# Order of work in a four-layer attention kernel: query sets, the launch's statistics, and products on rounded weights

## The chip, the cores and the metric

The kernel runs on one Trainium2 chip, on 8 cores at once. Four cores hold one image each (of two), and each of the four finishes a quarter of the tokens of the last layer. The metric is the device time of the slowest core in microseconds, as the median of several runs. The engines of a core are TensorE (PE in the profile, with its weight loads as PEld), VectorE (DVE), ScalarE (ACT), GpSimd (POOL) and the queue that issues most transfers (SP).

## The reference

Input is a float32 tensor of 2 x 32 x 32 tokens with 768 channels. Each of four layers adds an attention of the group-normalised tokens to them:

```python
x = x + _L0_conv_ref(_gn(x), ...)   # 7x7 neighbourhood attention, 12 query heads, 4 key/value heads
x = x + _L1_conv_ref(_gn(x), ...)   # dense attention, 12 heads, relative positions
x = x + _L2_conv_ref(_gn(x), ...)   # dense attention, 12 heads
x = x + _L3_conv_ref(_gn(x), ...)   # dense attention, 12 heads, relative positions

def _gn(v, G=32, eps=1e-5):
    g = v.reshape(B_, H_, W_, G, C_ // G)
    m = jnp.mean(g, axis=(1, 2, 4), keepdims=True)
    s = jnp.var(g, axis=(1, 2, 4), keepdims=True)
    return ((g - m) / jnp.sqrt(s + eps)).reshape(v.shape)

# the core of a dense layer
attn = jnp.einsum('bqc,bkc->bqk', q * scale, k)   # + relative terms in layers 1 and 3
attn = jax.nn.softmax(attn, axis=-1)
out = jnp.einsum('bqk,bkc->bqc', attn, v)
return out @ proj_w.T + proj_b
```

## The kernel before, in words

Channels lie on the 128 partitions in six chunks `c`, tokens along the columns, so a layer's activations are six tiles of 128 x 1024. Float32 precision is kept by splitting: a value is rounded to a format that TensorE multiplies in one pass (the high half, by ScalarE), and the rest is taken by a subtraction (the low half, by VectorE or GpSimd). A product of weights and activations is then three matmuls: high by high, high weights by low activations, low weights by high activations. In `weights_by_x` these are lines 597, 598 and 599, for one chunk and 512 tokens, so a half of a projection block is 18 matmuls.

Weights come in blocks of 128 output channels. `blocks(layer)` gives their order, and they alternate between two buffers `wraw`, `whigh` and `wlow`. A block is loaded by the SP queue, which waits until the low half of the block two before it was made. ScalarE rounds it (`split_high`, line 1058), GpSimd takes the low half (`split_low`, line 1619). Semaphores `w_high0/1` and `w_low0/1` tell TensorE of each.

Layers 0, 1 and 2 make q, k and v for all tokens. `first_products` does the first two q blocks in step with the normalisation, `q_products` the four others in halves `i` of 512 tokens; i = 4 is the first half of the third block. Layer 3 makes k and v for all tokens and q for the core's own 256 tokens (`own_q_products`, lines 670 to 672, 18 matmuls of 256 columns for a block).

The attention is a loop over steps `s`, one tile of 128 queries of one head each. At a step TensorE makes part of the next pair's k or v (`fill`), the scores of tile s (lines 833 to 841), and the values of an earlier tile (line 901). VectorE takes the negative maximum (line 1505), ScalarE the exponential (line 1231), VectorE the reciprocal of the sum (1510), GpSimd scales (1663), VectorE transposes blocks (1529). The queries go in as sets of 2 tiles (4 in layer 0), split again in two: `sa` (high) by ScalarE at line 1184 (`set_high`; in layer 0 by GpSimd at line 1642) and `sl` (low) by GpSimd at line 1656 (`set_low`). On GpSimd's queue the set of a step stands behind the scaling of the tile before. A pair of heads takes 16 steps in layers 1 and 2; ScalarE has bank reads of `fill` at five of them, and makes a set in each even step. Layer 3 has four steps for a pair.

A normalisation takes statistics by VectorE (line 1291, two for each chunk), for three chunks at a time a small chain between VectorE and TensorE (`norm`, stages 0 to 5: mean of the groups, variance, and the constants `rstd` and `nshift`), and then for each chunk a rounded copy by ScalarE (`norm_high`, line 1049), a plain one by VectorE (`plain`, 1337) and the difference (`rest`, 1343), for which the first product waits. In the launch the chunks arrive one by one.

Of the kernel before, what the change touches and what calls it, by code (L numbers as in the profile page):

```python
# [8 lines left out]
ACT = mybir.ActivationFunctionType  # L9
AX = mybir.AxisListType  # L10

P = 128
# [229 lines left out]
def build(nc, xT_in, wq_in, wk_in, wv_in, wo_in, params_in, rel_in, rel_own_in,  # L242
          onehot_in, mask_in, ident_in, ind_in, indT_in, own_in, x_mid, out):
    with ExitStack() as ctx:
# [312 lines left out]
        def _(pe):  # L557
# [33 lines left out]
            def unit(u):  # L591
# [9 lines left out]
                def high_is_ready(what, n):  # L601
                    place = u.place(what, n)
                    pe.wait_ge(S[f"w_high{place % 2}"], u.at(f"w_high{place % 2}", place // 2 + 1))

                def split_is_ready(what, n):
# [35 lines left out]
                def q_products():  # L641
                    for n in range(2, PAIRS):
                        slot = split_is_ready("q", n)
                        for h in range(2):
                            i = 2 * n + h
                            pe.wait_ge(S["q_act"], u.at("q_act", i - 3))
                            pe.wait_ge(S["q_dve"], u.at("q_dve", i - 3))
                            for c in range(CH):
                                mm = weights_by_x(scb[:, i % 4, :], slot, c, h)
                            mm.then_inc(S["q_ps"], 1)  # L650
# [7 lines left out]
                def own_q_products():  # L658
                    pe.wait_ge(S["picked"], u.at("picked", QUARTERS + 3))
                    for n in range(PAIRS):  # L660
                        slot = split_is_ready("q", n)
                        if n in (2, 3):
# [5 lines left out]
                        for c in range(CH):  # L668
                            w_high, w_low = whigh[:, slot, c, :], wlow[:, slot, c, :]
                            pe.matmul(psum, w_high, own_high[:, c, :], start=(c == 0), stop=False)  # L670
                            pe.matmul(psum, w_high, own_low[:, c, :], start=False, stop=False)
                            mm = pe.matmul(psum, w_low, own_high[:, c, :], start=False, stop=(c == CH - 1))
                        mm.then_inc(S["q_ps"], 1)
# [360 lines left out]
        def _(act):  # L1034
# [32 lines left out]
            def unit(u):  # L1067
# [36 lines left out]
                def v_round(n, g, bank):  # L1104
                    act.wait_ge(S["v_ps"], u.at("v_ps", n * 2 + g + 1))
                    behind = 3 if kind == 2 else 2
                    if n >= behind and g == 0:
                        act.wait_ge(S["value_ps"], u.at("value_ps", 2 * (n - behind + 1) * HT[kind] // VALUE_STEP[kind]))
                    act.activation(value_half(kind, n, g), bank.rearrange("p (a b) -> p a b", a=2),  # L1109
                                   ACT.Copy).then_inc(S["v_done"], 1)  # L1110

                def first_keys(h):
                    for e in range(2):
                        k_read(0, h, e, first_key_bank(kind, h))
# [25 lines left out]
                else:  # L1140
# [5 lines left out]
                    for r in range(rows):  # L1146
# [29 lines left out]
                if kind == 2:  # L1176
                    act.wait_ge(S["q_dve"], u.at("q_dve", PAIRS))

                def set_high(k):
                    if k >= SET_RING[kind]:  # L1180
                        act.wait_ge(S["score_ps"], u.at("score_ps", (k - SET_RING[kind] + 1) * PARTS[kind]))
                    wide = PARTS[kind] * P
                    part = k * PARTS[kind] % HT[kind] * P
                    act.activation(set_of(kind, k, 0),  # L1184
                                   heads[:, head_at(kind, k * PARTS[kind] // HT[kind]), part:part + wide],
                                   ACT.Copy).then_inc(S["s_high"], 1)

# [55 lines left out]

                for k in range(SET_RING[kind] if kind else 0):
                    set_high(k)
                for s in range(u.last_steps() + 1):
                    for i in u.outs_of(s - 1):
                        out_read(i)
                    fill(s)
                    if kind < 2 and s in PAIR_STEP[kind]:  # L1250
                        pair_high(PAIR_STEP[kind][s])
                    if kind < 2 and s in PART_STEP[kind]:
                        pair_high(*PART_STEP[kind][s])
                    if kind and u.set_at(s) is not None:
                        set_high(u.set_at(s))
                    if kind == 0 and 0 <= s - TURN[kind] < u.tiles:
# [32 lines left out]
        def _(dve):  # L1289
# [325 lines left out]
        def _(pool):  # L1615
# [9 lines left out]
            def unit(u):  # L1625
# [11 lines left out]
                def set_high(k):  # L1637
                    if k >= SET_RING[kind]:
                        pool.wait_ge(S["score_ps"], u.at("score_ps", (k - SET_RING[kind] + 1) * PARTS[kind]))
                    wide = PARTS[kind] * P  # L1640
                    part = k * PARTS[kind] % HT[kind] * P
# [4 lines left out]
                if kind == 0:  # L1646
                    pool.wait_ge(S["mask_in"], u.at("mask_in", 16 * PAIRS))
                    pool.wait_ge(S["q_act"], u.at("q_act", 2 * PAIRS))
                    pool.wait_ge(S["q_dve"], u.at("q_dve", 2 * PAIRS))

# [134 lines left out]
```

## Time and profile before

| | us |
|---|---|
| median of 3 runs (lowest to highest) | 1485.88 (1483.43 to 1487.94) |
| profiled execution, its time | 1485.71 |
| its span, slowest core | 1483.6 |
| span of the eight cores | 1476.0 to 1483.6 |
| TensorE busy | 1383.5 |
| VectorE busy | 953.1 |
| ScalarE busy | 730.0 |
| GpSimd busy | 574.0 |

Layer 0 lasts to about 310 us of the span, layer 1 to 813, layer 2 to 1259, and layer 3 to the end. A row of the timeline gives the start, the duration, the engine, the line and the operation, and in brackets how long its engine had been idle before it and what ended that.

### The profile page before, as it was taken

The page shows a single profiled execution, that of the slowest core. Times are in us where ns is not written, and L with a number is a line of the kernel's source. Part 1 is how long each engine was busy: PE and PEld are TensorE (multiplying, and loading weights), DVE is VectorE, ACT ScalarE, POOL GpSimd, SP SyncE. Part 2 cuts the span into 40 slices and gives each one's busy share as a digit, 9 for nine tenths or more (in the row PEclk, how much of TensorE's full clock was granted, in tenths as well). Part 3 has the DMA queues.
Part 4 walks back from the last instruction along what each step waited for, and adds up shares of the span by engine and source line. Part 5 has one row for each costly group of instructions (what it writes and reads, how often), then busy time and mean ns, then how long its engine had stood idle before and what let it go on. Part 6 is the DMA issues. An engine that isn't in the chain of part 4 may idle for free.

```text
span 1483.6 us, 20447 instructions; the slowest of 8 cores (1476.0 to 1483.6 us)
## 1 busy us (share of the span) xinstructions
PE 1383.5 (93%) x7356; PEld 989.5 (67%) x7356; DVE 953.1 (64%) x1458; ACT 730.0 (49%) x1350; POOL 574.0 (39%) x554
## 2 busy tenths in 40 slices
PE   4999889999999999999899999999998799899997
PEld 3777667876666666665567775665665467678775
DVE  5335586543386877768936448888889937554563
ACT  2347786235864545555512456555556513444441
POOL 1246584211154444444511235445455511323330
PEclk9999999999999999999999999999999999989999
DMA  4510001521047666677773117777777761323535
GB/s 132 138 43 2 1 1 43 183 80 33 22 114 164 162 147 161 147 160 169 167 203 117 43 43 167 171 173 181 171 174 179 172 177 47 97 95 86 125 75 131
DMA packets 62675, 174.20 MB, mean 117 GB/s; under 512 B 16880, under 2 KB 17904, under 8 KB 62448
## 3 DMA queue, kind: packets, MB, share of 16 engines
q1 hardware_dynamic: 59424, 165.30, 45.5%
q10 hardware_dynamic: 3152, 7.61, 1.3%
q8 instruction: 59, 0.97, 0.3%
q14 instruction: 40, 0.33, 0.1%
HBM read 52.51 MB, written 7.08 MB: 40 GB/s over the span
## 4 chain that ended last, share of the span: by engine, by line
PE 73%; DVE 12%; POOL 3%; issue 3%; ACT 3%; SPq 3%; DMA 3%; DVEq 0%; ACTq 0%; POOLq 0%
PE scb L930 10%; PE pvb L901 5%; DVE negmax L1505 4%; PE scb L597 4%; PE ptb L901 4%; PE pjb L597 4%; PE scb L836 4%; PE scb L598 4%; PE scb L599 4%; PE pjb L598 3%; PE pjb L599 3%; PE ptb L597 3%; DVE turns L1529 3%; PE scb L840 3%; PE scb L841 3%
## 5 line engine op out<-in xcount | busy, mean ns | idle before, releaser
L1663 POOL TENSOR_SCALAR probs<-probs,rinv 128x1024 f32<-128x1024 f32 (+2 forms) x312 | 299.7, 962 | 444.2 <-DVE rinv L1510 443.8
L1231 ACT ACTIVATE probs<-scb,negmax 128x1024 f32<-128x1024 f32 (+2 forms) x300 | 281.1, 937 | 311.6 <-DVE negmax L1505 309.3
L1505 DVE TENSOR_REDUCE negmax<-scb 128x1 f32<-128x1024 f32 (+2 forms) x300 | 298.3, 994 | 182.7 <-PE scb L841 88.2
L1619 POOL TENSOR_TENSOR wlow<-wraw,whigh 128x768 fp32r<-128x768 f32 x82 | 151.8, 1853 | 407.8 <-ACT whigh L1058 407.7
L1529 DVE STREAM_TRANSPOSE turns<-probs 128x1024 f32<-128x1024 f32 x216 | 265.0, 1227 | 2.6 <-DMA ring<-turns 1.1
L597 PE MATMUL scb<-xh,whigh 128*128 128x512 f32 x282 | 113.6, 403 | 7.2 <-POOL wlow L1619 3.7
L836 PE MATMUL scb<-ma,sa 128*128 128x512 f32 (+2 forms) x248 | 103.2, 416 | 13.1 <-POOL sl L1656 10.7
L1058 ACT ACTIVATE whigh<-wraw 128x768 fp32r<-128x768 f32 x82 | 68.8, 840 | 91.5 <-PE scb L930 37.6
L598 PE MATMUL scb<-xl,whigh 128*128 128x512 f32 x282 | 110.8, 393 | 0.0
L599 PE MATMUL scb<-xh,wlow 128*128 128x512 f32 x282 | 110.5, 392 | 0.0
L901 PE MATMUL ptb<-ring,vals 128*64 128x256 f32 x768 | 105.5, 398 | 4.9 <-DMA ring<-turns 4.9
L901 PE MATMUL pvb<-ring,vals 128*64 128x256 f32 x768 | 103.5, 391 | 1.2 <-DMA ring<-turns 1.2
L1656 POOL TENSOR_TENSOR sl<-x,sa 128x256 fp32r<-128x256 f32 (+1 forms) x116 | 94.1, 812 | 25.2 <-ACT sa L1184 24.5
L597 PE MATMUL pjb<-xh,whigh 128*128 128x512 f32 x228 | 98.0, 430 | 4.4 <-ACT vals L1109 2.5
L833 PE MATMUL scb<-ma,sa 128*128 128x512 f32 x192 | 81.3, 423 | 15.1 <-POOL sl L1656 13.8
L598 PE MATMUL pjb<-xl,whigh 128*128 128x512 f32 x228 | 89.9, 394 | 0.0
L599 PE MATMUL pjb<-xh,wlow 128*128 128x512 f32 x228 | 89.7, 393 | 0.0
L840 PE MATMUL scb<-ma,sl 128*128 128x512 f32 x216 | 85.7, 397 | 0.0
L841 PE MATMUL scb<-ml,sa 128*128 128x512 f32 x216 | 85.3, 395 | 0.0
L901 PEld LDWEIGHTS ptb<-ring,vals 128*64 128x64 f32 x768 | 48.0, 138 | 53.4 <-issue 32.5
L1425 DVE TENSOR_SCALAR x<-scb,bq 64x512 f32<-64x512 f32 (+1 forms) x42 | 29.8, 717 | 79.6 <-PE scb L599 59.8
L901 PEld LDWEIGHTS pvb<-ring,vals 128*64 128x64 f32 x768 | 46.9, 136 | 49.2 <-issue 32.6
(196 smaller groups left out, 2786.7 us busy)
## 6 DMA issues: line engine op xcount, KB each, us to landing
ring<-turns SPq DMA_DIRECT2D x864, 128.0 KB, 2.4
wraw<-wq_in SPq DMA_DIRECT2D x24, 384.0 KB, 4.1
wraw<-wk_in SPq DMA_DIRECT2D x20, 384.0 KB, 3.3
wraw<-wv_in SPq DMA_DIRECT2D x20, 384.0 KB, 3.2
wraw<-wo_in SPq DMA_DIRECT2D x18, 384.0 KB, 3.4
x_mid<-x ACTq DMA_DIRECT2D x12, 512.0 KB, 5.6
probs<-x_mid SPq DMA_DIRECT2D x12, 512.0 KB, 4.0
x<-xT_in SPq DMA_DIRECT2D x6, 512.0 KB, 10.4
```

The lines of the kernel that those rows point to most:

```text
L597: pe.matmul(bank, w_high, xh[:, c, cols], start=(c == 0), stop=False)
L598: pe.matmul(bank, w_high, xl[:, c, cols], start=False, stop=False)
L599: return pe.matmul(bank, w_low, xh[:, c, cols], start=False, stop=(c == CH - 1))
L836: pe.matmul(psum, q_high, ma[:, kv % 3, keys], start=True, stop=False)
L840: pe.matmul(psum, q_low, ma[:, kv % 3, keys], start=False, stop=False)
L901: mm = pe.matmul(value_bank(1, group)[side * D:(side + 1) * D, 0, cols], value_tile(1, head // 2, kt, head % 2), key_tile(half, kt), start ...
L930: mm = pe.matmul(bank, w_low if part == 2 else w_high, (out_low if part == 1 else out_high)(i)[:, cols], start=(first and part == parts[0] ...
L1231: act.activation(prob_of(kind, g, t), score_of(kind, g, t), ACT.Exp, bias=negmax[:, g % COLS:g % COLS + 1], accum_out=rsum[:, g % COLS:g % ...
L1505: dve.tensor_reduce(negmax[:, g % COLS:g % COLS + 1], score_of(kind, g, t), AX.X, ALU.max, negate=True).then_inc(S["max_done"], 1)
L1529: dve.transpose(flipped_tile(g), prob_of(kind, g, g % HT[kind])).then_inc(S["flipped"], 1)
L1619: pool.tensor_tensor(wlow[:, slot], wraw[:, slot], whigh[:, slot].bitcast(F32), ALU.subtract) \
L1663: pool.tensor_scalar(prob, prob, rinv[:, g % COLS:g % COLS + 1], 1.0, ALU.mult, ALU.mult) \
```

## The change

Four things are done.

1. In `q_products` the first half of the third block waits for the rounded weights alone, runs its twelve matmuls with them, and then waits for the low half and runs the six others. In `own_q_products` every block does so.
2. ScalarE's `set_high` in the loop stands ahead of `fill` and `pair_high` of the same step (layers 1 to 3). In layer 2 the first two sets stand ahead of the first keys; in layers 1 and 3 they stay where they were.
3. In layer 0, GpSimd's first three sets wait for the reads of their own heads' q each, and the fourth for all, in place of one wait for all ahead of the first.
4. In the launch, VectorE takes the chain of the first normalisation as far as its inputs allow before the statistics of chunks 3 to 5: stages 0 to 2, statistics of chunk 3 around stage 3, stages 4 and 5, and then chunks 4 and 5.

```diff
                 def q_products():
                     for n in range(2, PAIRS):
-                        slot = split_is_ready("q", n)
+                        slot = high_is_ready("q", n)
+                        if n > 2:
+                            split_is_ready("q", n)
...
+                            if i == 4:
+                                for c in range(CH):
+                                    pe.matmul(scb[:, 0, :], whigh[:, slot, c, :], xh[:, c, 0:HALF], start=(c == 0), stop=False)
+                                    pe.matmul(scb[:, 0, :], whigh[:, slot, c, :], xl[:, c, 0:HALF], start=False, stop=False)
+                                split_is_ready("q", n)
+                                for c in range(CH):
+                                    mm = pe.matmul(scb[:, 0, :], wlow[:, slot, c, :], xh[:, c, 0:HALF], start=False,
+                                                   stop=(c == CH - 1))
+                                mm.then_inc(S["q_ps"], 1)
+                                continue
...
+                    if BARE[u.layer]:
+                        act.wait_ge(S["q_dve"], u.at("q_dve", 2 * PAIRS))
+                        for k in range(SET_RING[kind]):
+                            set_high(k)
...
-                for k in range(SET_RING[kind] if kind else 0):
+                for k in range(SET_RING[kind] if REL[u.layer] else 0):
                     set_high(k)
                 for s in range(u.last_steps() + 1):
                     for i in u.outs_of(s - 1):
                         out_read(i)
+                    if kind and u.set_at(s) is not None:
+                        set_high(u.set_at(s))
                     fill(s)
...
-                    if kind and u.set_at(s) is not None:
-                        set_high(u.set_at(s))
...
             norm(first, 0, 0)
+            norm(first, 0, 1)
+            norm(first, 0, 2)
             stats_in(3, 0)
-            norm(first, 0, 1)
+            norm(first, 0, 3)
             stats_in(3, 1)
-            stats_in(4, 0)
-            norm(first, 0, 2)
-            stats_in(4, 1)
-            norm(first, 0, 3)
-            stats_in(5, 0)
             norm(first, 0, 4)
-            stats_in(5, 1)
             norm(first, 0, 5)
+            for c in (4, 5):
+                for h in range(2):
+                    stats_in(c, h)
...
+                    if k < SET_RING[kind]:
+                        pair = head_at(0, k * PARTS[0] // HT[0]) // 2
+                        pool.wait_ge(S["q_act"], u.at("q_act", 2 * (pair + 1)))
+                        pool.wait_ge(S["q_dve"], u.at("q_dve", 2 * (pair + 1)))
```

On TensorE, a q block of layer 3 (`high` and `low` are the halves of the own tokens) reads before:

```order
L672 MATMUL scb<-high,wlow 128x256
L670 MATMUL scb<-high,whigh 128x256 [waits w_low0]
L671 MATMUL scb<-low,whigh 128x256
L672 MATMUL scb<-high,wlow 128x256
...
L672 MATMUL scb<-high,wlow 128x256
L670 MATMUL scb<-high,whigh 128x256 [waits k_low,w_low1]
```

And now:

```order
L683 MATMUL scb<-high,whigh 128x256 [waits w_high0]
L684 MATMUL scb<-low,whigh 128x256
...
L683 MATMUL scb<-high,whigh 128x256
L684 MATMUL scb<-low,whigh 128x256
L687 MATMUL scb<-high,wlow 128x256 [waits w_low0]
L687 MATMUL scb<-high,wlow 128x256 x5
L683 MATMUL scb<-high,whigh 128x256 [waits k_low,w_high1]
```

The six matmuls on the low weights moved to the end of the block, and the wait for them with them.

On VectorE, after the sums of the first three chunks in the launch (`bst` statistics, `gsum` to `nshift` the chain), before:

```order
L1291 BN_STATS bst<-x 128x6 [waits x_in3,gn_dve]
L1309 TENSOR_SCALAR gsum<-ptb 32x1 [waits gn_pe]
L1291 BN_STATS bst<-x 128x6 [waits gn_dve]
L1291 BN_STATS bst<-x 128x6 [waits x_in4]
L1313 COPY cmean<-ptb 128x3 [waits gn_pe]
...
L1316 TENSOR_TENSOR dev<-dev,mv 128x3 [waits gn_dve]
L1291 BN_STATS bst<-x 128x6 [waits gn_dve]
L1319 TENSOR_SCALAR gsum<-ptb 32x1 [waits gn_pe]
L1291 BN_STATS bst<-x 128x6 [waits x_in5,gn_dve]
L1323 TENSOR_SCALAR var<-ptb 128x3 [waits gn_pe]
L1291 BN_STATS bst<-x 128x6 [waits gn_dve]
L1327 RECIPROCAL rstd<-root 128x3 [waits gn_act]
```

And now:

```order
L1328 TENSOR_SCALAR gsum<-ptb 32x1 [waits gn_pe,gn_dve]
L1332 COPY cmean<-ptb 128x3 [waits gn_pe,gn_dve]
...
L1335 TENSOR_TENSOR dev<-dev,mv 128x3 [waits gn_dve]
L1310 BN_STATS bst<-x 128x6 [waits x_in3,gn_dve]
L1338 TENSOR_SCALAR gsum<-ptb 32x1 [waits gn_pe]
L1310 BN_STATS bst<-x 128x6 [waits gn_dve]
L1342 TENSOR_SCALAR var<-ptb 128x3 [waits gn_pe]
L1346 RECIPROCAL rstd<-root 128x3 [waits gn_act,gn_dve]
...
L1351 SCALAR_TENSOR_TENSOR nshift<-cmean,rstd 128x3 [waits gn_dve]
L1310 BN_STATS bst<-x 128x6 [waits x_in4,gn_dve]
L1310 BN_STATS bst<-x 128x6
L1310 BN_STATS bst<-x 128x6 [waits x_in5]
```

The four statistics of chunks 4 and 5 moved from among the chain to behind it.

On ScalarE, from the last q reads of layer 2 into its first steps (`ma` keys, `vt` and `vals` values, `sa` sets), before:

```order
L1058 ACTIVATE whigh<-wraw 128x768 [waits q_ps,w_in1]
L1094 ACTIVATE ma<-ptb,par 64x512 [waits k_ps] x4
...
L1109 ACTIVATE vals<-ptb 128x512 [waits v_ps] x2
L1184 ACTIVATE sa<-x 128x256 [waits q_dve]
L1184 ACTIVATE sa<-x 128x256
...
L1101 ACTIVATE vt<-pjb,par 128x512 [waits vt_ps]
L1184 ACTIVATE sa<-x 128x256 [waits score_ps]
L1231 ACTIVATE probs,rsum<-scb,negmax 128x1024 [waits max_done]
```

And now:

```order
L1073 ACTIVATE whigh<-wraw 128x768 [waits q_ps,w_in1]
L1132 ACTIVATE sa<-x 128x256 [waits q_dve]
L1132 ACTIVATE sa<-x 128x256
L1109 ACTIVATE ma<-ptb,par 64x512 [waits k_ps] x4
...
L1124 ACTIVATE vals<-ptb 128x512 [waits v_ps] x2
...
L1132 ACTIVATE sa<-x 128x256 [waits score_ps]
L1116 ACTIVATE vt<-pjb,par 128x512 [waits vt_ps]
L1250 ACTIVATE probs,rsum<-scb,negmax 128x1024 [waits max_done]
```

The first two sets moved ahead of the keys, and each set of the loop ahead of the read in its step. GpSimd's instructions stand in the same order as before in all four layers.

## Rows read from the trace of the kernel before

**Rows 1.** The page, busy time, share of span and instructions of TensorE and others:

```profile
PE 1383.5 (93%) x7356; PEld 989.5 (67%) x7356; DVE 953.1 (64%) x1458; ACT 730.0 (49%) x1350; POOL 574.0 (39%) x554
```

**Rows 2.** Timeline, third q block of layers 0, 1, 2: TensorE, and ScalarE's rounding:

```profile
47.02 0.50 PE L597 MATMUL scb<-xh,whigh 128*128 128x512 f32 x1 [0.81 <-POOL wlow L1619]
316.65 0.83 ACT L1058 ACTIVATE whigh<-wraw 128x768 fp32r<-128x768 f32 x1
319.45 0.50 PE L597 MATMUL scb<-xh,whigh 128*128 128x512 f32 x1 [0.70 <-POOL wlow L1619]
820.88 0.83 ACT L1058 ACTIVATE whigh<-wraw 128x768 fp32r<-128x768 f32 x1
823.65 0.50 PE L597 MATMUL scb<-xh,whigh 128*128 128x512 f32 x1 [2.17 <-POOL wlow L1619]
```

**Rows 3.** Timeline, the last two q blocks of layer 3:

```profile
1293.78 0.28 PE L671 MATMUL scb<-low,whigh 128*128 128x256 f32 x1
1293.90 0.28 PE L672 MATMUL scb<-high,wlow 128*128 128x256 f32 x1
1294.36 0.84 ACT L1058 ACTIVATE whigh<-wraw 128x768 fp32r<-128x768 f32 x1 [2.02 <-DMA wraw<-wq_in]
1297.14 0.38 PE L670 MATMUL scb<-high,whigh 128*128 128x256 f32 x1 [2.97 <-POOL wlow L1619]
1300.90 1.04 PE L692 MATMUL ptb<-ident,x 128*128 128x128 f32 x8
```

**Rows 4.** The chain that ended last, start and length, same stretch:

```profile
1289.39 4.95 DMA wraw<-wq_in
```

**Rows 5.** Stretches of TensorE: us, busy and count, granted clock, DMA share, GB/s:

```profile
1297.00:1301.00 4.00, 3.86 (x19) 0.57 0.56 148
```

**Rows 6.** Timeline of the launch, all engines:

```profile
15.01 0.69 DVE L1291 BATCH_NORM_STATS2 bst<-x 128x6 f32<-128x512 f32 x1 [3.07 <-DMA x<-xT_in]
15.80 1.43 PE L574 MATMUL ptb<-gsum,indT 32*128 32x1 f32 x6 [3.26 <-DVE gsum L1309]
22.31 2.38 ACT L1049 ACTIVATE xh<-x,nshift,rstd 128x1024 fp32r<-128x1024 f32 x2 [1.59 <-DVE nshift L1332]
22.70 0.81 DVE L1337 TENSOR_SCALAR probs<-x,rstd,nshift 128x1024 f32<-128x1024 f32 x1
25.50 1.83 POOL L1619 TENSOR_TENSOR wlow<-wraw,whigh 128x768 fp32r<-128x768 f32 x1 [10.30 <-ACT whigh L1058]
25.70 0.76 PE L597 MATMUL scb<-xh,whigh 128*128 128x512 f32 x1 [0.64 <-DVE xl L1343]
```

**Rows 7.** Timeline, the normalisation ahead of layer 1, VectorE and GpSimd:

```profile
282.87 2.47 DVE L1337 TENSOR_SCALAR vt<-x,rstd,nshift 128x1024 f32<-128x1024 f32 x1
282.94 1.85 POOL L1619 TENSOR_TENSOR wlow<-wraw,whigh 128x768 fp32r<-128x768 f32 x1 [9.28 <-ACT whigh L1058]
```

**Rows 8.** Waits of TensorE: for whom, us in total, times, longest:

```profile
PE scb L833 <- POOL sl L1656: 13.8, 10, 2.7
PE scb L836 <- POOL sl L1656: 10.7, 11, 3.2
```

**Rows 9.** The page, costliest groups: GpSimd's low parts of sets:

```profile
L1656 POOL TENSOR_TENSOR sl<-x,sa 128x256 fp32r<-128x256 f32 (+1 forms) x116 | 94.1, 812 | 25.2 <-ACT sa L1184 24.5
```

**Rows 10.** Timeline, layer 2: a key read, and the set used at 976.50:

```profile
951.90 1.39 ACT L1094 ACTIVATE ma<-pjb,par 64x512 fp32r<-64x512 f32 x2
955.30 1.53 DVE L1435 SCALAR_TENSOR_TENSOR ma<-pjb,par,ma 64x512 fp32r<-64x512 f32 x2
971.27 0.41 ACT L1184 ACTIVATE sa<-x 128x256 fp32r<-128x256 f32 x1
974.64 1.12 POOL L1663 TENSOR_SCALAR probs<-probs,rinv 128x1024 f32<-128x1024 f32 x1 [3.64 <-DVE rinv L1510]
975.73 0.72 POOL L1656 TENSOR_TENSOR sl<-x,sa 128x256 fp32r<-128x256 f32 x1
976.50 0.50 PE L833 MATMUL scb<-ma,sa 128*128 128x512 f32 x1 [1.15 <-POOL sl L1656]
```

More of the change, by code:

```diff
@@ L603, in high_is_ready @@
                     pe.wait_ge(S[f"w_high{place % 2}"], u.at(f"w_high{place % 2}", place // 2 + 1))
+                    return place % 2
                 def split_is_ready(what, n):
@@ L660, in own_q_products @@
                     for n in range(PAIRS):
-                        slot = split_is_ready("q", n)
+                        slot = high_is_ready("q", n)
                         if n in (2, 3):
@@ L668, in own_q_products @@
                         for c in range(CH):
-                            w_high, w_low = whigh[:, slot, c, :], wlow[:, slot, c, :]
+                            w_high = whigh[:, slot, c, :]
                             pe.matmul(psum, w_high, own_high[:, c, :], start=(c == 0), stop=False)
                             pe.matmul(psum, w_high, own_low[:, c, :], start=False, stop=False)
-                            mm = pe.matmul(psum, w_low, own_high[:, c, :], start=False, stop=(c == CH - 1))
+                        split_is_ready("q", n)
+                        for c in range(CH):
+                            mm = pe.matmul(psum, wlow[:, slot, c, :], own_high[:, c, :], start=False, stop=(c == CH - 1))
                         mm.then_inc(S["q_ps"], 1)
@@ L1110, in v_round, with set_high @@
                                    ACT.Copy).then_inc(S["v_done"], 1)
+                def set_high(k):
+                    if k >= SET_RING[kind]:
+                        act.wait_ge(S["score_ps"], u.at("score_ps", (k - SET_RING[kind] + 1) * PARTS[kind]))
+                    wide = PARTS[kind] * P
+                    part = k * PARTS[kind] % HT[kind] * P
+                    act.activation(set_of(kind, k, 0),
+                                   heads[:, head_at(kind, k * PARTS[kind] // HT[kind]), part:part + wide],
+                                   ACT.Copy).then_inc(S["s_high"], 1)
                 def first_keys(h):
@@ L1177, in unit @@
                     act.wait_ge(S["q_dve"], u.at("q_dve", PAIRS))
[L1179 to L1186, printed above, removed]
                 def out_read(i):
@@ L1639, in set_high @@
                         pool.wait_ge(S["score_ps"], u.at("score_ps", (k - SET_RING[kind] + 1) * PARTS[kind]))
+                    if k < SET_RING[kind]:
+                        pair = head_at(0, k * PARTS[0] // HT[0]) // 2
+                        pool.wait_ge(S["q_act"], u.at("q_act", 2 * (pair + 1)))
+                        pool.wait_ge(S["q_dve"], u.at("q_dve", 2 * (pair + 1)))
+                    elif k == SET_RING[kind]:
+                        pool.wait_ge(S["q_act"], u.at("q_act", 2 * PAIRS))
+                        pool.wait_ge(S["q_dve"], u.at("q_dve", 2 * PAIRS))
                     wide = PARTS[kind] * P
@@ L1647, in unit @@
                     pool.wait_ge(S["mask_in"], u.at("mask_in", 16 * PAIRS))
-                    pool.wait_ge(S["q_act"], u.at("q_act", 2 * PAIRS))
-                    pool.wait_ge(S["q_dve"], u.at("q_dve", 2 * PAIRS))
                 def set_low(k):
```

## The prediction, made before the change was run

> **What bounds the kernel now.** I read the page's busy times first: TensorE works 1383.5 us of a span of 1483.6 [rows 1], so only its 100 us of idle time can be won, plus what it runs at its lower clock. Then I read the waits of TensorE, line by line, and walked its timeline for every gap above 0.3 us. The gaps that this edit can touch are of four sorts: the wait for the low half of a weight block at the third q block of layers 0, 1 and 2 [rows 2]; the same wait at the q blocks of layer 3 [rows 3]; the start of the launch, where nothing is multiplied before 25.7 us [rows 6]; and the wait for the low part of a query set, the largest sum of all, 13.8 and 10.7 us over 21 waits [rows 8]. The reader is to see for each which engine came last, and what that engine had waited for itself. Rows outside these places are shifted as a whole: the steady loops are paced by TensorE and VectorE against each other, so time won ahead of a loop stays won.
>
> **Third q block, layers 0 to 2.** Before, TensorE waited for both halves of the block: 0.81, 0.70 and 2.17 us [rows 2]. Now it waits for the rounded half alone, runs twelve matmuls on it, and only then needs the low half. In layer 1 ScalarE has rounded by 316.65 + 0.83 = 317.48, and TensorE came free at 319.45 - 0.70 = 318.75, so all 0.70 goes; layer 0 has the same order of events, and I take 0.78 of 0.81. In layer 2 the rounding ends at 820.88 + 0.83 = 821.71, and TensorE was free at 823.65 - 2.17 = 821.48: a wait of about 0.3 stays, 1.85 goes. The low half comes 1.9 us after the rounded one. A matmul of 256 columns starts 0.12 after the one before it [rows 3], one of 512 so some 0.23, and twelve last 2.7: the low half is there in time. The next blocks have slack, since 36 matmuls (8.2 us) cover 0.84 + 1.83 of splitting. Sum: **-3.3 us**; bounds 0 (something else refills the gap) and -3.7 (the whole gaps).
>
> **q blocks of layer 3.** Six blocks of 18 matmuls of 256 columns. Here the weights arrive in a chain that TensorE isn't part of: GpSimd finishes a low half, its buffer is loaded again, ScalarE rounds it, GpSimd makes the next low half. The load that started at 1289.39 took 4.95 us [rows 4], the rounding ran 1294.36 to 1295.20, and TensorE started the last block at 1297.14 after 2.97 us of waiting [rows 3]. None of these times depends on the order of the matmuls, so the low half still comes at 1297.1. What changes is that twelve of the 18 are nearly done by then. The last block took from 1297.14 to 1300.90, 3.76 us, 0.21 a matmul where 0.12 is usual [rows 3], at a mean granted clock of 0.57, so mostly at 1.2 GHz of the two levels 1.2 and 2.4 [rows 5]; the engine had been idle before it. New: start 1295.25, and idle again before that, by about 2.8 us, so I take the lower clock again. Twelve by 0.21 end at 1297.8, six more at 1299.0: **-1.9 us**. At the full clock six matmuls of 0.12 behind 1297.14 end at 1297.9: bound -3.0. The other bound is -1.4: if the low clock reaches into the transposes behind the block, their 1024 columns cost 0.5 more (0.12 for 256 at the full clock). What is next behind them (the relative position rows) waits for reads that follow TensorE, and moves with it.
>
> **The launch.** VectorE took the sums of the third statistics chunk and then sat in the queue position of chunk 3, which waits for its data until 15.01, before it scaled the group mean. TensorE lost 3.26 us to that [rows 6]. Now the mean is scaled at about 12.6, the deviation is ready at 15.05, chunk 3's two statistics (0.69 a piece by its record, 0.65 apart) fill the waits for the second gather (0.6, to 15.7) and spread (1.43 by [rows 6] and handovers, to 17.4), and ScalarE's root and VectorE's seven small operations of 0.2 each end near 18.9: ScalarE starts the first normalised chunk at 19.1 in place of 22.31. But VectorE must still take four statistics (2.6) and three sums of them (0.39) before its first own normalised chunk. That one starts at 22.0 in place of 22.70 [rows 6]. If nothing collides, the first product starts 0.7 earlier.
>
> Something does collide. ScalarE rounds the second weight block after two chunks, 25.50 - 22.31 = 3.19 us after its start GpSimd begins the low half [rows 6]. From 19.1 this makes 22.3, in the middle of VectorE's first normalised chunk (22.0 to 22.8) where before it fell behind all of this work. The same meeting is in the profile at layer 1: GpSimd starts at 282.94, when VectorE's first chunk ends, and VectorE's second chunk is recorded with 2.47 us where it takes 0.81 [rows 7]. That costs 1.66. So the first product starts 3.0 us after 22.0 as before, plus 1.66, less 0.15 for a small operation that now hides in it: 26.5 in place of 25.70, +0.8. Before, GpSimd's low half began only at 25.50, and what it held up on VectorE lay behind TensorE's first matmuls, so that this is gone now is worth nothing. The first matmuls run at twice the usual spacing, and if their speed rises at the same moment as before, half of the delay comes back. I take **+0.6 us**, bounds -0.7 (no collision) and +1.3 (GpSimd gets in ahead of the first chunk too).
>
> The Trainium skill, "SBUF — State Buffer", section "SBUF: two separate sides", says that VectorE and GpSimd share one pair of SBUF ports, held as a lock for a whole instruction, so that the later of the two stands still. By that rule the launch ends 0.8 late, without it 0.7 early; row 282.87 agrees with the rule.
>
> **Query sets, ScalarE.** In layers 1 to 3 ScalarE now rounds a set ahead of the bank reads of the same step, and in layer 2 the first two sets ahead of the first keys. I cost this at **0**. GpSimd's idle time ahead of the low parts that a rounding by ScalarE ended is 24.5 us [rows 9], and its timeline has all of it in layer 3, where TensorE never waits 0.3 us for a set after the first. In layers 1 and 2 GpSimd never waits for ScalarE there. The wait at 976.50 shows what it does wait for: the rounded set was there at 971.27 + 0.41 = 971.68, and GpSimd began the low part only at 975.73, because its queue had a scaling first, which waited for VectorE's reciprocal until 974.64 [rows 10]. An earlier rounding only waits longer. In layer 2 the first low parts stand behind a weight block on GpSimd's queue, as before. The reads are put back by 0.41: the key read that ran from 951.90 to 953.29 would end at 953.7, and VectorE takes it up at 955.30 [rows 10]. No semaphore wait is new there, as ScalarE has done the exponential of the step before, which already implies the scores that the set waits for.
>
> **Query sets, GpSimd (layer 0).** Each of the first sets waits for its own heads only. GpSimd's order hasn't changed, and two weight roundings stand ahead, which themselves come after all reads of q. The waits were satisfied long before: 0, and the wait of 3.2 us (the longest on line 836 [rows 8]) stays.
>
> **Sum.** -3.3 - 1.9 + 0.6 + 0 + 0 = -4.6 us. The profiled execution took 1485.7 with a span of 1483.6, so 2.1 lie around it and its time is the median of the three runs (1485.88) to 0.2. Forecast 1481.3, a span near 1479. About 0.3%, or 4.5 us, is the least that a measurement of this kernel can tell from no change; the forecast sits at that edge.
>
> **Rivals.**
> - *No collision at the launch* (0.15): VectorE's second chunk gets in before GpSimd. For it: the two meet within 0.3 us. Against: the row of layer 1. Gain -3.3 - 1.9 - 0.7 = -5.9: 1480.0.
> - *The q gaps refill* (0.13): time won ahead of the loops is lost at their first waits, or another low clock stretch falls on busy matmuls. A stretch like that of [rows 5] costs up to 1.7 us. Two of these, or half of the q gain: 1484.
> - *Earlier sets count* (0.05): if the 21 waits were for ScalarE's sets, 0.41 off each gives 8 more, 1473. [rows 9, 10] speak against it.
> - *Slower* (0.05): the sets put bank reads back by 0.41 us at some 40 steps (three of 16 for five pairs in two layers, the rest in layer 3), 16 us if every read is on the path. It decides where a read's slack is under 0.41; the one in [rows 10] has 2.0, and in layer 3 ScalarE idles before the read, so the set fits in. It takes more than half of the 40 to end over 0.3% slower; price up to +12: 1490 at a middle value of 22 steps.
>
> **How the numbers follow.** The forecast has 0.62, with its own range of 1479.5 to 1483. The range 1477.5 to 1484.8 takes in the launch without collision, the full clock in layer 3, and most of the refilled gaps; it leaves out the last two rivals. Faster by over 0.3%: half of the forecast's share (0.32), the launch rival (0.13), the sets (0.05), 0.50. Slower 0.05. Within 0.3%: 0.45.
>
> **What would show it.** TensorE's gaps before the third q block are gone in layers 0 and 1 and near 0.3 in layer 2; the last q block of layer 3 starts near 1295.3 less what was won before, with a second, short stop before its last six. At the launch the first normalised chunk of ScalarE starts near 19.1, VectorE's second one shows about 2.4 us with GpSimd's low half inside it, and the first product starts at 26.5. The waits for low parts of sets keep their sum of 24.5 us to about 1. Wrong is the forecast if these sums fall, if VectorE waits for ScalarE's key reads in layers 1 and 2, or if the first product starts before 25.7.

## The result and the profile after

The changed kernel takes **1479.6 us** (median of six executions; before 1485.8): a ratio of **0.9957, 95% interval 0.9943 to 0.9970**, 6.2 us or 0.43% faster. The forecast was -4.6 us, 1481.3, range 1477.5 to 1484.8. The profiled execution took 1480.67 with a span of 1478.7 on core 4 (before 1485.71 and 1483.6). In some executions, and in the profiled one of two kernels below (waits alone, three waits), the cores of a die ran at a lower granted clock; these stand in no ratio and no mean, and of those two profiles only waits, loads and packets are read.

The time is that of the slowest of eight cores, and the spans of one execution differ by several microseconds (1476.0 to 1483.6 in the profile before, 1472.8 to 1478.7 after). To tell parts of 1 or 2 us apart I also use the *mean span*: the average over the eight cores and over a kernel's executions. It is 1480.7 for before (62 executions beside all runs, 1480.3 to 1481.0 within one group) and 1475.15 after (five executions): **-5.6**. One standard error of such a difference is 0.2 to 0.6 us, by kernel, and 0.4 for the change.

TensorE's busy time is that of [rows 1]. The page of the changed kernel, busy times and the low parts of sets:

```profile
PE 1383.9 (94%) x7356; PEld 989.0 (67%) x7356; DVE 954.3 (65%) x1458; ACT 727.0 (49%) x1350; POOL 575.8 (39%) x554
...
L1679 POOL TENSOR_TENSOR sl<-x,sa 128x256 fp32r<-128x256 f32 (+1 forms) x116 | 95.3, 823 | 9.1 <-ACT sa L1132 8.5
```

GpSimd's wait for ScalarE's rounded sets fell from 24.5 to 8.5 us [rows 9]. What TensorE waits for, changed kernel, the lines on sets and weights (us in total, times, longest):

```profile
PE scb L848 <- POOL sl L1679: 13.8, 10, 2.7
PE scb L851 <- POOL sl L1679: 10.8, 11, 3.2
PE scb L597 <- DVE xl L1362: 4.8, 4, 1.9
PE scb L683 <- ACT whigh L1073: 1.5, 2, 1.2
PE scb L687 <- POOL wlow L1637: 0.5, 2, 0.2
PE scb L653 <- ACT whigh L1073: 0.3, 1, 0.3
```

The first two lines are [rows 8] again: the sets bring TensorE nothing. The low half of a weight block is waited for only in layer 3, twice, for 0.2 each. Before layer 2's third block 0.3 is left, as forecast.

The launch (timeline, core 4, all engines) answers to [rows 6]:

```profile
12.51 0.35 DVE L1324 BATCH_NORM_AGGREGATE mv<-bst 128x2 f32<-128x12 f32 x3
14.74 1.80 POOL L1637 TENSOR_TENSOR wlow<-wraw,whigh 128x768 fp32r<-128x768 f32 x1 [14.30 <-ACT whigh L1073]
15.52 1.04 DVE L1333 TENSOR_TENSOR dev<-mv,cmean 128x3 f32<-128x3 f32 x1
20.95 2.37 ACT L1064 ACTIVATE xh<-x,nshift,rstd 128x1024 fp32r<-128x1024 f32 x2 [1.30 <-DVE nshift L1351]
23.85 0.81 DVE L1356 TENSOR_SCALAR probs<-x,rstd,nshift 128x1024 f32<-128x1024 f32 x1
24.13 2.19 POOL L1637 TENSOR_TENSOR wlow<-wraw,whigh 128x768 fp32r<-128x768 f32 x1 [7.59 <-ACT whigh L1073]
24.76 2.12 DVE L1356 TENSOR_SCALAR vt<-x,rstd,nshift 128x1024 f32<-128x1024 f32 x1
28.16 0.77 PE L597 MATMUL scb<-xh,whigh 128*128 128x512 f32 x1 [1.95 <-DVE xl L1362]
```

The first product is 2.46 us later than before on this core. 0.92 of it is the third chunk's data, which landed later here. Two collisions with GpSimd are in the rows: the deviation takes 1.04 in place of 0.16 inside the first low half, and the second normalised chunk 2.12 in place of 0.81 beside the second one. ScalarE's first normalised chunk starts at 20.95, and not near 19.1 as forecast.

The last two q blocks of layer 3 (timeline, TensorE), and the load behind the last one (chain that ended last), answer to [rows 3, 4]:

```profile
1289.26 0.28 PE L683 MATMUL scb<-high,whigh 128*128 128x256 f32 x1
1290.87 0.98 PE L687 MATMUL scb<-high,wlow 128*128 128x256 f32 x6
1292.12 0.38 PE L683 MATMUL scb<-high,whigh 128*128 128x256 f32 x1 [0.26 <-ACT whigh L1073]
1294.04 0.98 PE L687 MATMUL scb<-high,wlow 128*128 128x256 f32 x6 [0.24 <-POOL wlow L1637]
1294.86 0.38 PE L707 MATMUL ptb<-ident,x 128*128 128x128 f32 x2
```

```profile
1282.12 3.48 DMA wraw<-wq_in
1288.42 2.78 DMA wraw<-wq_in
```

The block runs in two pieces, as forecast. But its load took 2.78 us and not 4.95, and TensorE kept its full clock. The stage of layer 3, from its first own q product to its first score, gained 4.2 us on this core where I had forecast 1.9, and 2.3 in the mean of the eight cores. That, and the question which part the 6.2 us belong to, is what the runs had to settle.

### The profile page after: what moved, and what is told of

Same layout as the page of the kernel before. It is cut to its first block, busy times and chain, and to the rows that moved or that the text cites. A ratio compares the mean times of both kernels' runs of the same rounds, so it can differ in the third digit from the quotient of the medians.

```text
span 1478.7 us, 20462 instructions; the slowest of 8 cores (1472.8 to 1478.7 us)
## 1 busy us (share of the span) xinstructions
PE 1383.9 (94%) x7356; PEld 989.0 (67%) x7356; DVE 954.3 (65%) x1458; ACT 727.0 (49%) x1350; POOL 575.8 (39%) x554
## 4 chain that ended last, share of the span: by engine, by line
PE 74%; DVE 13%; ACT 3%; POOL 3%; issue 3%; DMA 2%; SPq 2%; DVEq 0%; ACTq 0%; POOLq 0%
PE scb L945 10%; PE pvb L916 5%; DVE negmax L1523 5%; PE scb L597 4%; PE ptb L916 4%; PE pjb L597 4%; PE scb L598 4%; PE scb L599 4%; PE scb L851 4%; PE pjb L598 3%; PE pjb L599 3%; PE ptb L597 3%; DVE turns L1547 3%; PE scb L855 3%; PE scb L856 3%
## 5 line engine op out<-in xcount | busy, mean ns | idle before, releaser
L597 PE MATMUL scb<-xh,whigh 128*128 128x512 f32 x264 | 106.3, 403 | 4.8 <-DVE xl L1362 4.8
L598 PE MATMUL scb<-xl,whigh 128*128 128x512 f32 x264 | 103.7, 393 | 0.0
L599 PE MATMUL scb<-xh,wlow 128*128 128x512 f32 x264 | 103.5, 392 | 0.0
L848 PE MATMUL scb<-ma,sa 128*128 128x512 f32 x192 | 81.7, 426 | 14.1 <-POOL sl L1679 13.8
L945 PE MATMUL scb<-x_low,whigh 128*128 128x512 f32 x204 | 79.2, 390 | 0.0
```

The source lines that it names most:

```text
L597: pe.matmul(bank, w_high, xh[:, c, cols], start=(c == 0), stop=False)
L598: pe.matmul(bank, w_high, xl[:, c, cols], start=False, stop=False)
L599: return pe.matmul(bank, w_low, xh[:, c, cols], start=False, stop=(c == CH - 1))
L945: mm = pe.matmul(bank, w_low if part == 2 else w_high, (out_low if part == 1 else out_high)(i)[:, cols], start=(first and part == parts[0] ...
```

## One part of the change at a time

Four kernels are the one before with one part of the change each, by the hunks of the diff above: `own_q_products` alone, `q_products` alone, VectorE's order in the launch alone, the sets of ScalarE and GpSimd alone.

> The kernel before with one part of the change: the six q blocks of layer 3 multiply by the rounded half first. My theory as predicted: -1.9 us of time (bounds -1.4 and -3.0), the load behind the last block still takes near 5 us and the last six matmuls stop for its low half. Rival A: the whole -4.2 us that the stage gained between the two profiles belongs to this part, since with it the load comes earlier or quicker in every execution and TensorE keeps its full clock through the blocks. Rival B: the length of that load differs from one execution to the next whatever the kernel, so this part is worth about -2 to -3 in the median, and traces of kernels without it show long and short loads too.

> The kernel before with one part of the change: the first half of the third q block of layers 0 to 2 multiplies by the rounded half first. Theory: -3.3 us (0.8, 0.7 and 1.85), of which nothing comes back in the loops behind. Rival: layer 0's and layer 1's gain is lost again at the first wait behind (the set waits at about 102 and 353 us, or the reads of q), leaving -1.9 or less.

> The kernel before with one part of the change: VectorE runs the chain of the first normalisation ahead of the statistics of chunks 3 to 5. As predicted: +0.6 us. Theory now, from the profile after, where GpSimd's two low halves each hold up VectorE once (0.88 and 1.31 us) and one VectorE piece waits for data: first product at 27.2 when the third chunk's data land as before (25.70 before), +1.5 us of time. Rival: the late landing of the third chunk in that execution explained more, and the time is within 0.5 us of before.

> The kernel before with one part of the change: ScalarE rounds query sets ahead of bank reads, in layer 2 ahead of the first keys, and GpSimd's first sets in layer 0 wait for their own heads only. Theory: 0 us, TensorE's waits for sets keep their sum of 24.5 us to 1. Rival: the sets counted after all, -1 to -2 us, which then would have hidden a dearer launch in the whole; a rival on the other side: bank reads put back by 0.41 us cost +1 to +2.

| kernel | ratio of times, 95% interval | mean span, us against before in the same group |
|---|---|---|
| layer 3's q blocks alone | 0.9990 (0.9981 to 0.9999) | -2.3 |
| third q block alone | 0.9948 (0.9935 to 0.9961) | **-6.7** |
| launch alone | 1.0012 (1.0000 to 1.0023) | +1.0 |
| sets alone | 1.0007 (0.9985 to 1.0028) | +0.1 |

Layer 3's part is near its forecast of -1.9; rival A, that all 4.2 us are its own, falls, and rival B fits: its load took 3.95 to 5.10 us on six cores and 3.1 to 3.4 on two, and kernels without this part show both lengths too. In its profile the stage of layer 3 is 1.3 us shorter; the rest of the -2.3 was not traced. The sets are worth nothing in the mean span, to 0.6. The launch costs 1.0 on the average core and 1.8 by the ratio, near its later theory of +1.5. The third q block alone is worth twice its forecast of -3.3, more than all the gaps it removes (3.7), and at least as much as the whole change.

I read the same three stretches on all eight cores, from a layer's first product to its first score: the third block shortened them by 1.06, 1.14 and 1.82 us in layers 0, 1 and 2, 4.0 together. So of the excess some 0.6 lies in these stages and 2 to 3 us elsewhere. The 0.6 has the size of a restart. TensorE around the stop in layer 1, timeline before (the stopped matmul itself is in [rows 2]), and at the same block after:

```profile
318.36 0.39 PE L599 MATMUL scb<-xh,wlow 128*128 128x512 f32 x1
...
319.78 0.39 PE L598 MATMUL scb<-xl,whigh 128*128 128x512 f32 x1
```

```profile
320.82 0.39 PE L599 MATMUL scb<-xh,wlow 128*128 128x512 f32 x1
321.05 0.39 PE L653 MATMUL scb<-xh,whigh 128*128 128x512 f32 x1
321.27 0.39 PE L654 MATMUL scb<-xl,whigh 128*128 128x512 f32 x1
```

From the start of the matmul ahead of the stop to that of the second one behind it passed 1.42 us before and 0.45 after. A stop that the row gives as 0.70 costs 0.97: the stopped matmul starts 1.09 us behind the one ahead of it in place of 0.23, and the next one 0.33 behind it in place of 0.22.

## Where the rest of the third block's gain comes from

> The kernel before with the third q block's new order in layer 2 alone. All three layers together gave -6.7 us in the mean span of a core where the gaps in the rows add to 3.4 less what is left. Theory now: -1.9 here, no more, and layer 1's loop keeps its stretch at the low clock on most cores (7 of 8 before, none of 8 with all three); the rest of the -6.7 belongs to layers 0 and 1. Rival: the excess was a chance of that set of executions (short loads in layer 3 on all eight cores), then this one alone gives -1.9 as well and layers 0 and 1 will give -2.2. A third: the excess sits behind layer 2, then this one gives -4 or more.

The edit is `if i == 4 and u.layer == 2:`. Ratio 0.9967 (0.9954 to 0.9980), mean span **-4.0**: the third theory, an excess behind layer 2. The stage in layer 2 gained 1.8, and 1.7 more came in layer 3's q stage, whose code is that of before. There all eight cores waited 1.2 us or less for the last block, where before they waited 1.1 to 3.1.

That led to the queues. Besides the loads (q1) a core has a queue for instructions (q8), 59 packets of 16 KB in an execution. DMA queues in the microsecond 1290 to 1291 of before, core 4 (packets, MB, share of the 16 engines' time):

```profile
q1 hardware_dynamic: 24, 0.07, 64.4%
q8 instruction: 1, 0.02, 11.4%
```

This packet ran from 1290.60 to 1292.43, inside the load of [rows 4] that began at 1289.39 and took 4.95, and landed 1.91 behind the packet's end. With the third block's change alone the packet of core 4 is at 1284.37, ahead of this load, and the load takes 2.86. The change adds more than a new order: each q block from the third on now waits for the rounded half *and* for the low half, which already implies it. That is twelve more instructions in TensorE's queue ahead of layer 3. Three runs test this.

> The kernel before with nothing of the change except twelve more waits on TensorE, all met long before: the rounded half is waited for ahead of the low half in the q blocks 2 to 5 of layers 0 to 2. No matmul is moved. Theory (an instruction fetch is what lengthened the loads in layer 3): TensorE's queue reaches its next fetch of 16 KB twelve instructions earlier, the fetch begins about 7 us ahead of the last q block of layer 3 in place of 3.3 to 6.6, outside the load that this block waits for; that wait is 1.0 to 1.5 us on all eight cores (1.0 to 3.6 before), mean span of a core -1.2 to -2, ratio near 0.999. Rival: the short loads in the kernels with the new order in layer 2 come from that order, through the time at which layer 3 is reached, or from chance; then these waits change nothing, ratio 1.000, half of the cores with 2 us or more.

```diff
                     for n in range(2, PAIRS):
+                        high_is_ready("q", n)
                         slot = split_is_ready("q", n)
```

> The third q block's new order in layers 0 to 2, without the waits for the rounded half that the low half implies anyway: three waits more than before in place of twelve. Theory: the stops before the third blocks are gone as in the kernel with twelve (first product to first score 1.0, 1.1 and 1.8 us shorter in layers 0, 1 and 2), but the fetch stays near its old place in layer 3, on most cores 3.3 to 6.6 us ahead of the last q block, and half of them wait 2 us or more there: mean span -5 to -5.5 in place of -6.7. Rival: -6.7 again with short waits on all cores.

```diff
-                        slot = high_is_ready("q", n)
-                        if n > 2:
-                            split_is_ready("q", n)
+                        slot = (high_is_ready if n == 2 else split_is_ready)("q", n)
```

> The third q block's new order in layers 0 and 1 alone, with the twelve waits. Theory: -2.2 us from the stops (a stop of 0.8 costs 1.1 between the starts of the matmuls around it), -1.2 to -2 in layer 3 from the fetch, and layer 1's loop without its stretch at the low clock on nearly all cores, -1.4, against an added stretch in layer 0's loop, +0.8: together -4 to -5 in the mean span, and the stop of 2.2 in layer 2 unchanged. Rival: the excess over the stops belongs to layer 2's order alone; then -2.2.

| kernel | ratio, 95% interval | mean span |
|---|---|---|
| twelve met waits, nothing else | 0.9982 (0.9966 to 0.9999) | **-1.6** |
| third block, three waits in place of twelve | 0.9961 (0.9945 to 0.9977) | -5.1 |
| third block in layers 0 and 1, twelve waits | 0.9965 (0.9952 to 0.9977) | -4.1 |

Twelve waits that are met long before make the kernel faster. The next table is on the last q load of layer 3 (384 KB, as all blocks), in the eight kernels with the old order there: where the packet begins, counted from the start of the load, whether the load is complete (lands) before or behind the packet's end, how long it took, and how long the last q block was waited for.

| packet begins | lands, against the packet's end | kernels | cores | load, us | wait, us |
|---|---|---|---|---|---|
| 0.9 to 1.6 into the load | 1.6 to 2.0 behind | no added waits 10, three waits 1 | 11 | 3.7 to 5.3 | 1.9 to 3.6 |
| 2.3 to 2.9 into it | 1.1 to 1.2 behind | no added waits 5, three waits 3 | 8 | 4.3 to 4.9 | 2.3 to 3.2 |
| 2.3 to 3.0 into it | 0.1 to 0.6 ahead | no added waits 9, three waits 4 | 13 | 2.8 to 3.5 | 0.8 to 1.7 |
| before the load | | twelve waits | 32 | 2.8 to 3.5 | 0 to 1.5 |

No added waits are before, launch alone and sets alone; twelve are waits alone, third block alone, in layer 2, and in 0 and 1. Where in the load the packet begins doesn't alone decide the length: in the second and third group it begins at the same places. What parts long from short is whether the load lands behind the packet or ahead of its end. The loads of cores 0 and 1 of before (chain that ended last), with packets 2.60 and 2.34 into them:

```profile
1285.92 4.63 DMA wraw<-wq_in
```

```profile
1287.31 2.91 DMA wraw<-wq_in
```

The first packet ran to 1289.44 and its load landed at 1290.55; the second ran to 1290.55, and its load had landed at 1290.22. The transfers of the load itself show what is left to do behind a packet. In the changed kernel, core 3, the packet ran from 1283.79 to 1285.53, and from 1285.6 to 1286.8 the loads' queue had this:

```profile
q1 hardware_dynamic: 6, 0.02, 5.5%
```

Six transfers of 3 KB, one after the other, are the work of one of the 16 engines, the others being done. So here the packet held up what its own engine still had to move, and the load wasn't complete before that. For the loads of the second group, which land 1.1 us behind a packet that began late, the same is likely but not shown.

Twelve more instructions put the packet ahead of the last load on 32 cores of 32. On two of them it held up the load before instead (4.63 and 6.04 us; the fifth q block waited 0.9 and 2.23, the last one 0.3 and not at all). In the kernel with the waits alone, core 4, the last block and its load (timeline and chain):

```profile
1295.73 0.38 PE L672 MATMUL scb<-high,whigh 128*128 128x256 f32 x1 [1.44 <-POOL wlow L1621]
```

```profile
1289.52 3.40 DMA wraw<-wq_in
```

The load takes 3.40 where it took 4.95, the wait is 1.44 where it was 2.97.

Another piece is the clock. One stretch in layer 1's loop, granted clock in the fifth column, before and after:

```profile
444.00:448.00 4.00, 4.00 (x15) 0.57 0.93 208
```

```profile
444.00:448.00 4.00, 4.00 (x24) 1.00 0.93 210
```

At 0.57 the lower level of 1.2 GHz holds most of the stretch, 15 matmuls run where 24 do at 2.4 GHz, and some 1.6 us are lost; TensorE had stood still for 1.8 us just ahead, in both kernels. In layer 1's loop (400 to 776 us) 32 of 48 cores have such a stretch in the six kernels that keep the stops of layers 0 and 1 (before 7 of 8), and 2 of 48 in the six without these stops (the change 0 of 8). So it goes with the stops, and is worth 1.4 us in the mean (an estimate, 1.6 on seven cores of eight). Layer 0's loop gives some of it back the same way, an estimated 0.8 us with the third block alone and 1.6 in the whole change. Why a shift of 1 to 2 us does this is open: I only see which kernels have it.

> The kernel before with the new order in the q blocks of layer 3 and the twelve met waits in the q blocks of layers 0 to 2, nothing else. Alone the two gave -2.3 and -1.6 us in the mean span of a core. Theory: both shorten the same stop ahead of the last block, so together they give less than the sum, -2.7 to -3.2, about as layer 3's stage shows it in the kernel with all q parts (first own product to first score 2.3 shorter than before, where the two alone show 1.3 and 1.6). Rival: they add, -3.9, since one shortens the load and the other hides work behind it.

Ratio 0.9989 (0.9977 to 1.0000), mean span -1.6: less than either theory, though in the profile the stage of layer 3 is 2.2 shorter than before. The new order of layer 3 adds six waits of its own and lets TensorE run ahead to the rounded half, and the packet now holds up a load again, that of the fifth block: on five of eight cores 4.6 to 5.8 us pass from the low half that frees the buffer to the next rounding. The whole change has the same eighteen waits, and the same picture; its core 3, chain that ended last, with the packet at 1283.79:

```profile
1282.02 5.43 DMA wraw<-wq_in
```

So part of the packet's 1.6 us is missing in the whole change: its stage in layer 3 is 2.3 shorter, where the q blocks of layer 3 alone show 1.3 and the third block alone 1.6. That 0.6, and the 0.8 by which layer 0's loop gives back more, explain over half of why the parts (-6.7, -2.3, +1.0, +0.1) sum to -7.9 where the change gained 5.6. The rest isn't shown to be there: by the spread of the executions the difference of 2.3 has a standard error of about 1.2. A place to look is layer 2's loop, from its first score to layer 3's first own product: against the profile before it is 0.5 to 1.4 us longer in the five kernels with the new sets, the changed one at the upper end, and -0.3 to 0.6 in six without them.

## The launch

> The changed kernel with the launch's order of before, all else as changed. Theory (launch costs about 1 us in the mean span of a core, 1.3 between the third chunk's sums and the first product): first product 13.9 us after these sums on the mean of the cores in place of 15.1 to 15.4, time 1 to 2.5 us under the changed kernel, 0.9940 to 0.9947 of before. Rival: the launch's cost is swallowed by the moment at which TensorE's speed rises, then the ratio stays at 0.9957.

> The changed kernel, and GpSimd begins the second low half only when VectorE has finished the first remainder (a wait on that count). Theory: VectorE's second normalised chunk takes 0.81 again instead of 2.12, the first product comes 1.3 us earlier against the third chunk's sums (13.8 to 14.0 where the changed kernel has 15.1), time about 1 us under the changed kernel. Rival: without a collision at this place TensorE's first product still waits as long, because another input (ScalarE's chunk, the low half of the first block) is late: then no gain.

> As the run before, and GpSimd's first low half also waits until VectorE has the deviations of the first normalisation. Theory A: the deviation takes 0.16 us on all cores (up to 1.5 with the low half beside it), statistics that then run beside GpSimd keep their 0.69, and the first product comes 0.4 earlier than with one gate (13.4 to 13.6 after the sums). Theory B: statistics are held up by GpSimd too, then one takes up to 2.4, the second gather and spread wait behind it, and the first product comes 0.5 to 1.2 later than with one gate.

The first takes back VectorE's order; the 0.8 us of time that it wins is less than the 1 to 2.5 expected. The other two are the changed kernel with this on GpSimd, the last one with both waits, the one before without the line on `gn_dve`:

```diff
-            for place in range(2):
-                split_low(units[0], place)
+            pool.wait_ge(S["gn_dve"], units[0].at("gn_dve", 6))
+            split_low(units[0], 0)
+            pool.wait_ge(S["xn_ready"], units[0].at("xn_ready", 1))
+            split_low(units[0], 1)
```

| kernel | first product, us after the third chunk's sums (mean of 8 cores) | time, us | ratio, 95% interval | mean span |
|---|---|---|---|---|
| kernels of before with the old launch | 13.5 to 14.1 | | | |
| changed kernel | 15.1 (launch alone 15.4) | 1479.6 | 0.9957 (0.9943 to 0.9970) | -5.6 |
| without the launch's part | 14.1 | 1478.8 | 0.9948 (0.9934 to 0.9963) | -6.3 |
| second low half gated | 13.7 | 1478.9 | 0.9948 (0.9935 to 0.9961) | -6.6 |
| both gated | 13.5 | **1478.5** | **0.9945** (0.9933 to 0.9958) | -6.3 |

The collision of the second chunk is on all 16 cores of the two kernels with the new order alone (2.12 to 2.13 us each) and in none of the gated ones. With both gates, core 4 (VectorE and GpSimd):

```profile
14.14 0.16 DVE L1333 TENSOR_TENSOR dev<-mv,cmean 128x3 f32<-128x3 f32 x1
14.73 0.69 DVE L1310 BATCH_NORM_STATS2 bst<-x 128x6 f32<-128x512 f32 x1
14.78 1.80 POOL L1637 TENSOR_TENSOR wlow<-wraw,whigh 128x768 fp32r<-128x768 f32 x1 [14.34 <-DVE dev L1335]
15.50 0.69 DVE L1310 BATCH_NORM_STATS2 bst<-x 128x6 f32<-128x512 f32 x1
22.50 0.81 DVE L1356 TENSOR_SCALAR vt<-x,rstd,nshift 128x1024 f32<-128x1024 f32 x1
24.55 1.82 DVE L1333 TENSOR_TENSOR dev<-mv,cmean 128x3 f32<-128x3 f32 x1
```

Theory A of the last run holds: two statistics lie wholly inside GpSimd's low half and keep their 0.69. The first product comes 0.2 earlier than with one gate, though, and not 0.4. The second low half now stretches a deviation (1.82 in place of 0.16) that lies behind TensorE's first products, where before had it too. All three kernels beat the changed one by 0.7 to 1.0 us in mean span, about twice the standard error; by time alone their intervals and its own overlap. So a version ahead of both kernels is likely (1478.5 and 0.9945 with both gates), but its lead over the changed one rests on the mean span, and the changed one was not run beside them. The order of the three isn't settled.

## Why the prediction was right, and where it was wrong

The range held the time, and the direction was right. The sum was 1.6 us short. Its largest term was off by 3.4, and the sum came as near as it did only because the launch cost more than forecast and the parts didn't add up. That much is luck.

- **Third q block, layers 0 to 2: -3.3 forecast, -6.7 alone.** The gaps went as read: 0.81 and 0.70 to nothing, 2.17 to 0.3. Mis-sized was the cost of a stop, taken from the idle time in its row; the stages gained 4.0. The bound of -3.7, "the whole gaps", was too tight for the same reason. Missing was that added instructions move an instruction packet (-1.6 alone, in part absent in the whole change). And the step "time won ahead of a loop stays won" failed both ways: a stretch at the low clock went from layer 1's loop (-1.4), and layer 0's loop gave 0.8 to 1.6 back.
- **q blocks of layer 3: -1.9 forecast, -2.3 alone** (-1.5 us of time by the ratio). That twelve of the last block's matmuls run ahead of the low half held. The step "none of these times depends on the order of the matmuls, so the low half still comes at 1297.1" failed: the load's 4.95 us was no fixed part of the chain, it landed behind a packet, and core 4 had one of the longer waits of its eight. "I take the lower clock again" failed for the whole change too: the last block ran at the full clock on all eight cores (low for part of it on three of eight before, and on three with this part alone).
- **Launch: +0.6 forecast, +1.0 in mean span, +1.8 in time by the ratio.** The second collision came as forecast, 2.12 against 2.4, on every core; the rival without it falls. Missed was the first low half, which holds up the deviation (0.16 to 1.48 us, by core). The first product came 1.3 us later against the sums and not 0.8.
- **Query sets: 0 forecast, +0.1**, sure to 0.6. GpSimd's 16 us of waiting less did nothing for TensorE, and the waits kept their 24.6. The rivals "earlier sets count" and "slower", at 8 and up to 12 us, both fall.
- **q gaps refill:** it went the other way; more was won behind the stops than in them.

## What to carry to other kernels

Cost a stop of TensorE by the distance between the starts of the matmuls around it, not by the idle time in its row. Before a load's length is taken as given, look whether the load lands behind a packet of the instruction queue, and compare the eight cores: a length that differs from core to core for the same transfer has a cause that an edit elsewhere can move. Where one edit adds waits, even met ones, run the waits alone: here twelve of them were worth as much as some parts of the change.

## What the runs showed of the hardware

- A 384 KB load that lands behind a 16 KB instruction packet takes 3.7 to 5.3 us and lands 1.1 to 2.0 behind it, on 19 of the 64 cores in the table above. One that lands before the packet's end, or has none in it, takes 2.8 to 3.5, on the 45 others. The packet moves with the number of instructions in TensorE's queue (ahead of the load on 32 cores of 32 with twelve more, on none of 32 with three or none).
- GpSimd's subtraction from SBUF stretches VectorE's subtraction of two SBUF operands (0.16 to 1.04 in the changed kernel) and its scaled copy from SBUF to SBUF (0.81 to 2.12), but not its statistics (0.69 beside it) nor its small operations from PSUM. Where VectorE began first (23.85), GpSimd took 2.19 in place of 1.80. The Trainium skill, "GPSIMD Engine Reference", section "1. Specifications", restricts the contention to VectorE instructions in a 2-port mode or with two SBUF inputs. The rows of the subtraction, with its two SBUF inputs, and of the statistics agree; that the scaled copy runs in such a mode no row shows.
- The spacing of TensorE's first matmuls goes from 0.43 to 0.23 us at a moment 3.4 to 7.3 us after the first product, by core (112 cores in fourteen kernels). By these spacings that alone moves a core's span by an estimated 1.8 us, and is one reason to average over cores.
